# Loading rows 0 to 8 alone ahead of the first store of a pairwise-product kernel

## What was changed

`LOADS` lists tile, first row and end row of each load and stays as it is. SP issues only load 0 (rows 0 to 3) and ACT only load 1 (rows 4 to 7) at the start. Load 2 (rows 8 to 15) and load 3 (rows 16 to 31) are issued by ACT when the first and the second piece are computed. The four loads of the second tile are issued when the fifth, sixth, seventh and eighth piece are computed, where before it was the first to the fourth.

```diff
 LOADS = ((0, 0, 4), (0, 4, 8), (0, 8, 16), (0, 16, 32), (1, 0, 8), (1, 8, 16), (1, 16, 24), (1, 24, 32))
-SP_LOADS = (0, 2)
-ACT_FIRST_LOADS = (1, 3)
-
-ACT_LATER_LOADS = ((1, 4), (2, 5), (3, 6), (4, 7))
+SP_LOADS = (0,)
+ACT_FIRST_LOADS = (1,)
+
+ACT_LATER_LOADS = ((1, 2), (2, 3), (5, 4), (6, 5), (7, 6), (8, 7))
```

## The program it belongs to

```python
def reference(r_inputs):                     # (2048, 32, 64), f32
    F, D = (NUM_FIELDS, EMB_DIM)             # 32, 64
    x = inputs.reshape(-1, F, D)
    B = x.shape[0]
    xt = jnp.transpose(x, (0, 2, 1))
    had = jnp.einsum('bhd,bmd->bhmd', xt, xt)
    had = had.reshape(B, F, D, D)
    iu, ju = jnp.triu_indices(D, k=1)
    V = had[:, :, iu, ju]
    return V.reshape(B, -1)
```

## The kernel as it stood

| | before |
|---|---|
| time, median of 3 runs | 199.95 us (199.83 to 200.34) |
| profiled execution, its time | 200.26 us |
| profiled execution, span of the slowest core | 198.5 us |
| spans of all cores | 197.1 to 198.5 us |
| VectorE busy | 145.0 us (73%) |
| mean DMA rate of that core | 343 GB/s |

### One profiled run, no edit

The page is one execution under the profiler, slowest core; times in us unless marked ns, Lnnn a source line. Parts: engine busy times, 40 slices in busy tenths (PEclk is TensorE's granted clock), DMA queues, the critical chain, the costliest instruction groups (busy, mean ns, idle before and its releaser), DMA issues.

```text
span 198.5 us, 242 instructions; the slowest of 8 cores (197.1 to 198.5 us)
## 1 busy us (share of the span) xinstructions
DVE 145.0 (73%) x127; POOL 0.2 (0%) x4
## 2 busy tenths in 40 slices
DVE  1999999999999999999999999999793000000000
POOL 0000000000000000000000000000000000000000
DMA  5999999999999999999999999999999999999995
GB/s 129 313 394 360 356 357 362 352 350 355 360 353 366 360 332 350 343 352 360 350 344 358 342 344 353 355 346 350 349 348 355 350 361 349 353 356 351 337 355 229
DMA packets 9649, 68.17 MB, mean 343 GB/s; under 512 B 1072, under 2 KB 1328, under 8 KB 4656
## 3 DMA queue, kind: packets, MB, share of 16 engines
q1 hardware_dynamic: 8784, 66.46, 95.5%
q10 hardware_dynamic: 864, 1.70, 2.9%
HBM read 2.10 MB, written 66.06 MB: 343 GB/s over the span
## 4 chain that ended last, share of the span: by engine, by line
DMA 42%; DVE 32%; DVEq 1%; issue 0%; SPq 0%
DMA unit_dram<-products 40%; DVE products L164 32%; DMA x<-x_dram 2%; DVEq L129 1%; SPq L205 0%; SPq L204 0%; DVEq L174 0%
## 5 line engine op out<-in xcount | busy, mean ns | idle before, releaser
L164 DVE TENSOR_TENSOR products<-x 128x256 f32<-128x256 f32 (+4 forms) x127 | 145.0, 1226 | 5.3 <-DMA x<-x_dram 4.0
L242 POOL MEMSET const-bfloat16-1.0<- 128x1 bf16 x1 | 0.1, 101 | 0.0
L242 POOL MEMSET const-uint8-127<- 128x1 uint8 x1 | 0.1, 101 | 0.0
L242 POOL MEMSET const-float32-0.0<- 128x1 f32 x1 | 0.1, 98 | 0.2 <-issue 0.2
L242 POOL MEMSET const-float32-1.0<- 128x1 f32 x1 | 0.1, 98 | 0.0
## 6 DMA issues: line engine op xcount, KB each, us to landing
unit_dram<-products SPq DMA_DIRECT2D x10, 1312.0 KB, 7.7
unit_dram<-products SPq DMA_DIRECT2D x9, 1344.0 KB, 7.6
unit_dram<-products SPq DMA_DIRECT2D x8, 1376.0 KB, 8.1
unit_dram<-products SPq DMA_DIRECT2D x14, 512.0 KB, 9.5
unit_dram<-products SPq DMA_DIRECT2D x6, 1024.0 KB, 15.1
unit_dram<-products SPq DMA_DIRECT2D x2, 2048.0 KB, 19.5
unit_dram<-products SPq DMA_DIRECT2D x4, 992.0 KB, 5.9
unit_dram<-products SPq DMA_DIRECT2D x1, 3200.0 KB, 21.7
```

Source lines behind the costliest of these rows:

```text
L164: return nc.vector.tensor_tensor(out, in0, in1, MULT)
L242: nc = bacc.Bacc("TRN2", target_bir_lowering=False, num_devices=CORES)
```

## Measured

Run time went up by 1.5%.

The kernel became slower: 203.19 us (202.98 to 203.55, 4 runs) against 200.14 us (199.83 to 200.38, 4 runs) before. The ratio is 1.0149, 95% interval 1.0127 to 1.0171, about 3.05 us. The profiled execution's spans by core went from 197.1 to 198.5 us up to 198.5 to 201.6 us; their mean over the eight cores rose by 2.2 us (197.9 to 200.1), that of the slowest core by 3.1 us.

The account below looks back on a forecast made before the run. The prediction took the DMA engines as the bound: stores stand as if begun at 6.0 + 1.6 = 7.6 us instead of 7.0 us, 0.6 us later, giving 200.5 us, range 199.4 to 201.4 us.

Parts of the forecast that it names:

- That DMA time is the limit and VectorE is not: Whole kernel: DMA engines bind at the start and later, 332 to 394 GB/s in most slices; VectorE, 73% busy, does not.
- That the first product and first store come hardly earlier: At the start: the first two loads still head their queues, so product (3.97 us) and store issue (4.69 us) hardly move.
- An idle gap of 2.5 us, from 3.5 to 6.0 us: Between first loads and first store's data: engines have nothing to move for 2.5 us; data follows store issue by 1.3 us.
- That rows 8 to 31 would cost 1.6 us beside the stores: Under the first stores: these 0.79 MB cost 1.6 us, so stores stand as if begun at 7.6 instead of 7.0 us.
- That the second tile's place has no price: Second tile's loads, issued later among the stores: the prediction gave this move no term.
- No stall of VectorE for rows 8 to 31: First tile: rows 0 to 8 feed VectorE some 5.8 us, so later rows land in time; nothing added.
- The way to the other side: At the start: loads under stores almost free, full store rate from 6.0 us, 1.0 us less, 198.95 us; faster overall 0.24.

## Afterwards

### Why the prediction was wrong

The main cause of the 3.05 us: rows 8 to 31 no longer ran in the time in which no store can run yet. The DMA engines then stood idle for 2 us (from 3 to 5 us they moved 7 GB/s, before about 193 GB/s), and the loads gave back little of it beside the stores: in all they took 6.93 us of engine time instead of 7.57 us, and the stores became dearer (2.865 instead of 2.824 us per MB). With rows 8 to 31 moved alone the kernel took 202.86 against 200.13 us, ratio 1.0135 where the whole change has 1.0149. With rows 8 to 31 moved as well, but 0.79 MB of the second tile loaded in the gap and the rest of it behind the third piece, it took 201.61 against 201.66 us on another chip: no loss (ratio 1.0000, interval 0.9982 to 1.0018).

- **That DMA time is the limit and VectorE is not: right.** Over the first 60 us the mean core lost 2.2 us of DMA time, and its span rose by 2.2 us. With the gap filled by other bytes VectorE waited 0.4 to 1.9 us more for its rows, at no loss of time that can be seen.
- **That the first product and first store come hardly earlier: right.** On the same core the first store was issued at 4.11 us before and 4.17 us after; in the mean of eight cores at 4.34 and 4.13 us.
- **An idle gap of 2.5 us, from 3.5 to 6.0 us: right in kind, a little too long.** It lies from about 3 to 5 us: the first loads end at 3.15 us and the first store's data begins at 4.94 us in the mean, some 0.8 us behind its issue and not 1.3 us. Idle DMA time rose by 2.17 us (3.56 less 1.39).
- **That rows 8 to 31 would cost 1.6 us beside the stores, so that 0.6 us is lost in all: wrong, and this is the step that failed.** The term was too small, and the dearer stores had no term. Against the time from 3.5 to 7.0 us that rows 8 to 31 were taken to have filled before, 1.6 us was to save 1.9 us. Their packets took 2.95 us of engine time beside the stores and had taken 3.78 us before, 0.83 us saved. The second tile's loads, which also came later, took 0.20 us more, so all loads together saved 0.64 us (7.57 to 6.93 us); and the stores beside them cost 0.70 us more than at the price of before, which eats the saving. So the gap was lost in full: 2.17 - 0.64 + 0.70 = 2.2 us. The 1.6 us came from one stretch of the kernel before, 7.0 to 14.9 us at 390 GB/s, priced as if stores by themselves would have run at 357 GB/s there. With the second tile's loads moved behind the 19th to 22nd piece, stores by themselves ran at 375 GB/s in that stretch, and at 421 GB/s from 7 to 10 us. The high rate was little sign of cheap loads: stores by themselves were nearly as fast at that time. Put in for the 357 GB/s, the 375 GB/s make the 1.6 us about 1.9 us; so most of the miss lies elsewhere. Of the 1.6 us between 0.6 and 2.2 us, rows 8 to 31 make 1.1 us (0.83 us saved and not 1.9 us), the second tile's loads 0.2 us and the stores 0.7 us, less 0.3 us by which the idle time was shorter than 2.5 us.
- **That the second tile's place has no price: wrong.** The sum had no term for it. Moved alone behind the fifth to eighth piece it cost 1.0 us (201.11 against 200.13 us, ratio 1.0049, interval 1.0030 to 1.0067), with the idle time as before and the stores dearer, 2.887 instead of 2.824 us per MB. It does not add up in full: rows 8 to 31 alone cost 2.7 us and the whole change 3.05 us, and the intervals of these two overlap.
- **The rest of the 3.05 us**, 0.9 us over the mean of the cores, is spread between cores: the slowest core stood 0.6 us above the mean before (198.5 to 197.9 us) and 1.5 us after (201.6 to 200.1 us). This was not foreseen, and its cause was not tested.
- **No stall of VectorE for rows 8 to 31: right for the time.** On the slowest core it waited for a load once, at the start (3.4 us); on one of the eight cores it waited a second time, 0.34 us.
- **The way to the other side**, loads nearly free beside stores and 198.95 us, did not come about: the first store's data did begin 1.4 us earlier (4.94 against 6.34 us in the mean), but from 7 to 10 and 10 to 20 us the core moved 264 and 327 GB/s where it had moved 380 and 378.

### What to carry to other kernels

In a kernel like this one, bound by its DMA engines, the time between the first loads and the first store is free DMA time: fill it with loads that are needed later anyway, with the first rows in front of them in the queue. Here the second tile's loads filled it as well as rows 8 to 31 did (time ratio 1.0000). A rate from one mixed stretch doesn't tell what each part costs: count a load beside stores at most of the engine time that it takes ahead of them (here 2.95 against 3.78 us), allow for dearer stores (0.70 us here), and compare with a stretch of stores by themselves at the same time of the run.

### What the runs showed of the hardware

- The first stores run faster than the later ones. With the second tile's loads far later, stores by themselves moved 421 GB/s from 7 to 10 us (414 to 424 over the eight cores) and 351 GB/s from 10 to 20 us, and the slices of the pages before and after the change lie at about 350 GB/s from 30 us on. A fast stretch also stands where a mixed one ends: 404 GB/s from 20.2 to 25.2 us of the changed kernel, whose loads end at about 22 us, and about 400 GB/s from 45 to 50 us with the second tile's loads far later, which end at 48.3 us. The Trainium skill, "HBM Reference", section "Specifications (TRN2)", gives about 358 GB/s per core when both cores of a pair stream; the later slices lie close to it, the fast stretches above it, on all eight cores at once. What lets them run faster was not tried.
- Loads and stores together are not always faster or slower than stores alone: 262 GB/s (second tile's loads moved alone, 10 to 18 us), 313 GB/s (the same loads far later, 28 to 45 us), 387 GB/s (with the gap filled, 10 to 20 us, loads among the stores until about 14 us). Stores alone moved 351 GB/s from 10 to 20 us, with the second tile's loads far later. The runs don't settle what decides it.
- In the changed kernel one core of each neighbouring pair falls behind at the start. Windows from 5 to 10 us of one pair:

```profile
core 2: us, DVE busy (x) POOL busy (x), PEclk, DMA share, GB/s
...
5.00:10.00 5.00, 5.00 (x6) 0.00 (x0) 1.00 1.03 253
...
core 3: us, DVE busy (x) POOL busy (x), PEclk, DMA share, GB/s
...
5.00:10.00 5.00, 5.00 (x6) 0.00 (x0) 1.00 0.97 332
```

Core 2 moves 253 GB/s beside 332 GB/s of core 3; in the other three pairs it is 236 to 329, 253 to 315 and 259 to 345, and before the change no pair lay more than 21 GB/s apart. In the pair shown the lag lasts to the end: cores 2 and 3 have spans of 201.6 and 198.5 us, and the time is that of the slowest core. In the other pairs the spans differ by 0.4 to 0.5 us. Which core is slowest changes from run to run, and why one falls behind was not tried.
